# The last half batch's pair products first over 19 vectors, and eight tables gathered last in tiles of 4 tables by 32 samples

## The chip, the cores and the metric

The kernel runs on one core of one Trainium2 chip. The metric is the device time of one execution in microseconds (us); lower is better. Below, PE is TensorE, DVE is VectorE, ACT is ScalarE, POOL is GpSimd and SP is SyncE; PEld is PE's weight load.

## The reference

A recommendation model over a batch of 2048 samples, all in float32: a bottom network, 26 embedding rows a sample, the products of all pairs of the 27 vectors, and a top network.

```python
x = relu(dense @ Wb0 + bb0)            # 2048 x 13 -> 512
x = relu(x @ Wb1 + bb1)                # -> 256
d = relu(x @ Wb2 + bb2)                # -> 64
sp = emb[arange(26)[None, :], sparse_idx]      # 2048 x 26 x 64, from tables 26 x 12500 x 64
T = concatenate([sp, d[:, None, :]], axis=1)   # 27 vectors of 64
Z = einsum('bnd,bmd->bnm', T, T)
inter = Z[:, li, lj]                   # the 351 pairs below the diagonal
h = concatenate([d, inter], axis=1)    # 415
h = relu(h @ Wt0 + bt0)                # -> 512
h = relu(h @ Wt1 + bt1)                # -> 256
p = sigmoid(h @ Wt2 + bt2)             # -> 1
```

## The kernel before

The batch goes in 8 steps of 256 samples, each of two halves of 128. Of every half, 25 of the 26 tables are gathered by POOL, one indirect DMA for one table (line 307): 128 rows of 64 floats, a sample on each partition, into the tile `rows`. The 26th table is fetched row by row by SP and ACT into `fetched`, which DVE copies into `rows` (`move_fetched`). POOL gathers in table order; in the steps 0 to 6 both halves of a table follow each other, in the last step all 25 tables of half 0 come first and then all 25 of half 1. Tables are grouped in seven runs (`RUNS`, six of four and one of two), and semaphores count the landings of each run, in the last step of each run and half (`rows_landed_last`).

PE turns each table's tile (a transpose to PSUM, `ps_turn`, two buffers used in turn), so that the 64 dimensions lie on partitions. A spreading copy then puts it into `vecs_st`, where each sample's vectors lie side by side in 32 slots. In the last step (`turn_last`, line 368; `spread_last`) even runs are copied by ACT and odd runs by DVE, half 0 to partitions 0 to 63 and half 1 to 64 to 127. With all runs of a half there, PE computes the pair products, one small matmul a sample (`gram_last`, line 403): 32 stationary columns by 27 moving ones, 128 samples on four column groups of the array, all into `ps_gram`. Every float32 matmul of data shows as two records in the trace, a turn as one.

DVE turns the products in blocks of 32 by 32 so that samples lie on partitions (`turn_gram`, lines 712 and 714); ACT or DVE packs the 351 pairs out (`pack`, line 583 in the last step); PE turns them back in three tiles of 117 pairs (`turn_feat`, line 429), and a copy brings them to `feat_t` (`move_feat`, line 587). The first top layer (`top_0`: the part of d and the bias, line 440, and three tiles of pairs, line 446) sums 4 blocks of 128 outputs in PSUM; ACT clips blocks 0 and 1, DVE blocks 2 and 3. The second (`top_1_bias`, line 467; `top_1_sum`, line 477) follows, then on DVE the logit (line 738). After both halves of all steps ACT applies the sigmoid (line 644) and SP stores.

Each engine runs its own queue in the order that is written; semaphores alone order the engines among themselves. PE's order in the last step is written out by hand (`last_step`, line 523): the turns of half 0 with the top layers of step 6 between them (`land`); the products of half 0; the turns of half 1, with the turning back and the top layers of half 0 between them; the products of half 1; the d part of its first block and the bias of its second layer; turning back; the first and second top layer of half 1. DVE's and ACT's orders (lines 793 and 595) go with that. The weight rows of the first top layer are laid out on the host in the order of the pairs (`top_row_order`).

## Time and profile before

| | us |
|---|---|
| median of 3 runs | 532.41 |
| lowest to highest | 531.7 to 534.49 |
| the profiled execution, its time | 532.94 |
| its span, first to last instruction | 530.9 |
| POOL busy | 379.9 (72%) |
| PE busy | 307.7 (58%) |
| DVE busy | 245.5 (46%) |
| ACT busy | 13.8 (3%) |

The span is that of one profiled execution; its time is 2.0 us longer. Rows of the trace are in us from the span's start. A group's busy time is a sum over instructions, and an engine that is not the last to be waited for may idle at no cost; so a share of busy time over the span says little of a stage, and the rows of that stage are read instead. Durations of matmuls are modelled ends of pipelined work: of a row of several, the distance to the next row's start is the better measure of its time. "issue" is idle time in which the engine waited for nothing that the profile shows. PEclk is the granted clock of PE as a share of 2.4 GHz; it has two levels, 0.50 (1.2 GHz) and 1.00 (2.4 GHz), and a stretch's number is their mean.

### The profile page before, as it was taken

What the parts mean: (1) busy time and instruction counts of PE and PEld (TensorE: products, weight loads), DVE (VectorE), ACT (ScalarE), POOL (GpSimd) and SP (SyncE); (2) the same over time, 40 slices, a digit from 0 to 9 for tenths busy, and PEclk for the clock granted to TensorE, in tenths of its full rate; (3) what the DMA queues carried; (4) which work ended last, traced back from release to release, by engine and by line L of the source; (5) the groups of instructions that cost most, each with busy time, mean ns of one, the idle gap of its engine ahead of it and who ended that gap; (6) DMA issues with size and microseconds to landing.
All of it is one profiled execution on the core that took longest, in us unless ns stands there. A gap on an engine that the chain in (4) does not pass through costs nothing.

```text
span 530.9 us, 12271 instructions
## 1 busy us (share of the span) xinstructions
PE 307.7 (58%) x3370; PEld 228.0 (43%) x3370; DVE 245.5 (46%) x375; ACT 13.8 (3%) x23; POOL 379.9 (72%) x406
## 2 busy tenths in 40 slices
PE   3799983774372732637436274366245744489776
PEld 1233432762262621626225252365124632377665
DVE  5435766644463344545246352376254732532220
ACT  1000000000000000000000000000000000021201
POOL 5777777777777777777777777777777777777710
PEclk9998895776667655777557775669567776579587
DMA  6445424444344433443344442444334443333310
GB/s 200 39 28 30 28 30 27 30 30 29 29 30 29 28 28 28 30 29 27 29 28 28 28 30 27 29 28 28 28 28 29 28 28 27 27 28 26 29 11 1
DMA packets 19968, 16.88 MB, mean 32 GB/s; under 512 B 11683, under 2 KB 12972, under 8 KB 19897
## 3 DMA queue, kind: packets, MB, share of 16 engines
q0 software_dynamic: 12800, 13.13, 31.8%
q1 hardware_dynamic: 4378, 2.68, 4.6%
q10 hardware_dynamic: 2732, 0.51, 3.4%
q14 instruction: 47, 0.39, 0.3%
q8 instruction: 11, 0.18, 0.1%
HBM read 16.28 MB, written 0.01 MB: 31 GB/s over the span
## 4 chain that ended last, share of the span: by engine, by line
POOL 50%; issue 20%; DMA 15%; PE 9%; DVE 6%; POOLq 0%; ACT 0%; DVEq 0%; ACTq 0%
POOL rows L307 50%; DMA rows<-in_emb,idx_step 14%; PE ps_t L343 3%; DVE vecs_mv L702 3%; PE ps_turn L351 1%; PE ps_turn L365 1%; PE ps_gram L334 1%; PE ps_feat L334 1%; PE ps_t L477 1%; DMA idx_raw<-in_idx 1%; PE ps_t L446 1%; PE ps_gram L419 1%; DVE hb L659 1%; DVE vecs_st L702 0%; PE ps_feat L446 0%
## 5 line engine op out<-in xcount | busy, mean ns | idle before, releaser
L307 POOL DMA_INDIRECT rows<-in_emb,idx_step x400 | 378.3, 946 | 126.3 <-issue 123.5
L365 PE MATMUL ps_turn<-ident,rows 128*128 128x128 f32 x182 | 41.3, 370 | 146.9 <-DMA rows<-in_emb,idx_step 138.2
L702 DVE COPY vecs_st<-ps_turn 128x512 f32<-128x512 f32 (+1 forms) x49 | 46.9, 958 | 117.2 <-PE ps_turn L365 116.8
L365 PEld LDWEIGHTS ps_turn<-ident,rows 128*128 128x128 f32 x182 | 27.8, 186 | 161.0 <-issue 145.0
L702 DVE COPY vecs_mv<-ps_turn 64x512 f32<-64x512 f32 (+1 forms) x98 | 96.2, 981 | 0.7
L397 PE MATMUL ps_gram<-vecs_mv,vecs_st 128*32 128x54 f32 x1792 | 40.6, 275 | 34.6 <-DVE vecs_mv L702 20.3
L397 PEld LDWEIGHTS ps_gram<-vecs_mv,vecs_st 128*32 128x32 f32 x1792 | 37.3, 156 | 39.6 <-DVE vecs_mv L702 23.1
L477 PE MATMUL ps_t<-wt_sb,ht_t 128*128 128x256 f32 x128 | 50.4, 562 | 0.0
L712 DVE STREAM_TRANSPOSE gram_s<-ps_gram 128x864 f32<-128x864 f32 x16 | 17.3, 1082 | 51.7 <-PE ps_gram L397 41.0
L477 PEld LDWEIGHTS ps_t<-wt_sb,ht_t 128*128 128x128 f32 x128 | 34.6, 284 | 14.5 <-issue 7.8
L446 PE MATMUL ps_t<-feat_t,wt_sb 117*128 117x128 f32 x192 | 38.2, 354 | 0.6 <-ACT feat_t L587 0.6
L446 PEld LDWEIGHTS ps_t<-feat_t,wt_sb 117*128 117x128 f32 x192 | 35.5, 270 | 0.9 <-ACT feat_t L587 0.9
L343 PE MATMUL ps_t<-hb,wb_sb 128*128 128x512 f32 x64 | 31.8, 654 | 3.1 <-DVE hb L659 3.1
L446 PE MATMUL ps_feat<-feat_t,wt_sb 117*128 117x128 f32 x192 | 28.1, 285 | 0.0
L446 PEld LDWEIGHTS ps_feat<-feat_t,wt_sb 117*128 117x128 f32 x192 | 26.0, 205 | 0.0
L429 PE MATMUL ps_feat<-ident,feat 128*117 128x128 f32 x48 | 13.3, 403 | 19.3 <-DVE feat L720 17.2
L343 PEld LDWEIGHTS ps_t<-hb,wb_sb 128*128 128x128 f32 x64 | 13.3, 214 | 21.0 <-issue 16.2
L569 ACT ACTIVATE vecs_st<-ps_turn 64x512 f32<-64x512 f32 (+1 forms) x7 | 6.9, 979 | 478.0 <-PE ps_turn L381 478.0
L429 PEld LDWEIGHTS ps_feat<-ident,feat 128*117 128x117 f32 x48 | 9.1, 256 | 22.8 <-DVE feat L720 18.8
L738 DVE SCALAR_TENSOR_TENSOR ht_w<-ps_t,wt_sb 128x256 f32<-128x256 f32 x16 | 6.8, 424 | 25.0 <-PE ps_t L477 24.9
L440 PE MATMUL ps_t<-d_t,wt_sb 65*128 65x128 f32 x64 | 17.3, 365 | 0.0
L467 PE MATMUL ps_t<-bt_sb,ones 1*128 1x256 f32 x32 | 16.9, 621 | 0.0
(57 smaller groups left out, 218.9 us busy)
## 6 DMA issues: line engine op xcount, KB each, us to landing
fetched<-in_emb SPq DMA_DIRECT2D x1024, 0.2 KB
fetched<-in_emb ACTq DMA_DIRECT2D x1024, 0.2 KB
rows<-in_emb,idx_step POOLq DMA_INDIRECT x400, 3.6
wt_sb<-in_wt SPq DMA_DIRECT2D x1, 1024.0 KB
wb_sb<-in_wb SPq DMA_DIRECT2D x1, 512.0 KB
wt_sb<-in_wt SPq DMA_DIRECT2D x1, 512.0 KB
idx_raw<-in_idx SPq DMA_DIRECT2D x1, 175.0 KB, 3.2
wt_sb<-in_wt ACTq DMA_DIRECT2D x1, 128.0 KB
```

The costliest lines, as they stand in the source:

```text
L307: nc.gpsimd.indirect_dma_start(rows[:, t, h * DIM:(h + 1) * DIM], None, emb_rows, bass.IndirectOffsetOnAxis(idx_step[:, c:c + 1], 0)).then ...
L334: nc.tensor.matmul(ps_b0[m], wb0_sb[:, m * P:(m + 1) * P], x_t[:, bass.ds(c * CHUNK, CHUNK)], start=True, stop=True).then_inc(b0_summed, 1)
L343: summed = nc.tensor.matmul((ps_t0, ps_t1)[m][:, :], wb1_sb[:, k, m * P:(m + 1) * P], hb0[:, k, :], start=(k == 0), stop=(k == B0 // P - 1))
L365: turned = nc.tensor.transpose(ps_turn[r % 2][:, j, :], rows[:, first + j, :], ident[:, :])
L397: summed = nc.tensor.matmul(ps_gram[32 * v:32 * v + 32, b, g * 2 * VECS:(g + 1) * 2 * VECS], vecs_st[:, c, :], vecs_mv[:, c, :, :].rearran ...
L429: turned = nc.tensor.transpose(ps_feat[u][0:PAIR_ROWS, k, :], feat[:, u, k * PAIR_ROWS:(k + 1) * PAIR_ROWS], ident[:, :])
L440: nc.tensor.matmul(top_0_blocks(u, m // 2)[:, m % 2, :], wt0_sb[0:D_ROWS, PAIR_TILES, m * P:(m + 1) * P], d_t[:, u, :], start=True, stop=F ...
L446: summed = nc.tensor.matmul(top_0_blocks(u, m // 2)[:, m % 2, :], wt0_sb[0:PAIR_ROWS, k, m * P:(m + 1) * P], feat_t[:, u, k, :], start=Fal ...
L467: nc.tensor.matmul(ps_t1[:, 0:T1], ones[0:1, :], bt1_sb[:, :], start=True, stop=False)
L477: summed = nc.tensor.matmul(ps_t1[:, 0:T1], ht0_t[:, k, :], wt1_sb[:, k, :], start=False, stop=(k == T0 // P - 1))
L702: moved = nc.vector.tensor_copy(to, source)
L712: nc.vector.transpose(gram_s[u][:, 0:VECS * SLOTS], unit_products(VECS)).then_inc(gram_turned, 1)
```

## The change

Half 1 of the last step is split by tables. Its first 18 tables (0 to 15, 24 and 25), with d, make 19 vectors and 171 pairs, the early ones; they are gathered first (run 6, then runs 0 to 3) in 17 gathers of the old form. Tables 16 to 23 are gathered last, in eight gathers of another form: one brings 128 rows as before, but of four tables by 32 samples. These late rows are turned, copied (two operations of 128 columns where a run has two tiles) and multiplied by quarters of 32 samples: 32 matmuls of 8 moving columns for each quarter, against all 27 vectors as stationary columns.

The early pairs are packed, turned back in two tiles (86 and 85 pairs) and summed into the open sums of the first top layer, to which the d part was added in the middle of the early products. The late products are turned by one DVE transpose of 256 columns to tiles of (table, vector) by sample, turned once more by PE in two tiles, copied by ACT and DVE, and added to the same sums by eight matmuls (16 records), with the weight rows laid out for them and zeros where a pair doesn't count. The number of gathers stays 400. Two weight arrays of 512 KB are loaded more, and eight index columns, for which DVE sets the table offsets by eight small memsets at the start. The bias of the second layer moves into the middle of the early products. `LAST_RUNS` numbers the 12 runs of whole tables of the last step; half 1 has 7 to 11, and the late runs 0 to 4 come behind them.

The core of the diff; left out are the layouts of the weight rows, buffers and semaphores, and the copies of `spread_late` and `turned_late`:

```diff
+LATE = 4 * HEAD
+LATE_N = 8
+LATE_TILES = LATE_N // 4
+QUARTERS = 4
+EARLY = VECS - LATE_N
+EARLY_D = EARLY - 1
+EARLY_DELTAS = (EARLY - 1) // 2
+EARLY_PAIRS = EARLY_DELTAS * EARLY
+EARLY_TILES = [(0, (EARLY_PAIRS + 1) // 2), ((EARLY_PAIRS + 1) // 2, EARLY_PAIRS)]
+EARLY_VECS = list(range(LATE)) + list(range(LATE + LATE_N, VECS)) + list(range(LATE, LATE + LATE_N))
+LATE_RUNS = [(q, 0, LATE_TILES) for q in range(QUARTERS - 1)] + [(QUARTERS - 1, k, 1) for k in range(LATE_TILES)]
+LAST_RUNS = [(0, r) for r in range(NR)] + [(1, NR - 1)] + [(1, r) for r in range(HEAD)]
+LAST_NR = len(LAST_RUNS)
+IDX_COLS = STEPS * STEP_COLS + QUARTERS * LATE_TILES
...
+            sp.dma_start(wt0_early_sb[:, :, :], wt0_early.rearrange("k p n -> p k n")).then_inc(top_loaded, 16)
+            sp.dma_start(wt0_late_sb[:, :, :], wt0_late.rearrange("k p n -> p k n")).then_inc(top_loaded, 16)
...
-            for h in range(2):
-                for staged, lo, hi in parts:
-                    if h == 0:
-                        begin(STEPS - 1, staged, hi)
-                    for r in range(lo, hi):
-                        first = RUNS[r][0]
-                        for t in range(first, first + GATHERED[r]):
-                            gather(t, h, rows_landed_last[h][r])
+            for staged, lo, hi in parts:
+                begin(STEPS - 1, staged, hi)
+                for r in range(lo, hi):
+                    first = RUNS[r][0]
+                    for t in range(first, first + GATHERED[r]):
+                        gather(t, 0, rows_landed_last[0][r])
+            for h, r in LAST_RUNS[NR:]:
+                first = RUNS[r][0]
+                for t in range(first, first + GATHERED[r]):
+                    gather(t, h, rows_landed_last[h][r])
+            pool.wait_ge(idx_done, 6)
+            for l, (q, tile, n) in enumerate(LATE_RUNS):
+                for k in range(tile, tile + n):
+                    c = STEPS * STEP_COLS + k * QUARTERS + q
+                    nc.gpsimd.indirect_dma_start(late_rows(q, k)[:, DIM:], None, emb_rows,
+                                                 bass.IndirectOffsetOnAxis(idx_row[:, c:c + 1], 0)).then_inc(late_landed[l], 16)
...
-                pe.wait_ge(vecs_act, (NR * (h + 1) + 1) // 2)
-                pe.wait_ge(vecs_dve, i * NR + NR * (h + 1) // 2)
+                done = (NR, LAST_NR)[h]
+                pe.wait_ge(vecs_act, (done + 1) // 2)
+                pe.wait_ge(vecs_dve, i * NR + done // 2)
                 if h == 0:
                     pe.wait_ge(d_placed, STEPS)
                 else:
                     pe.wait_ge(gram_turned, i * 4 + 2)
                 part = slice(DIM * h, DIM * (h + 1))
+                n = (VECS, EARLY)[h]
                 for u in range(2):
+                    if h == 1 and u == 1:
+                        top_1_bias(i, 1)
+                        for m in range(T0 // P):
+                            top_0_d_last(m)
                     for g in range(HALF):
                         for v in range(4):
                             c = 64 * u + 16 * v + g
                             summed = nc.tensor.matmul(
-                                ps_gram[32 * v:32 * v + 32, u, g * VECS:(g + 1) * VECS],
-                                vecs_st[part, c, :], vecs_st[part, c, 0:VECS],
+                                ps_gram[32 * v:32 * v + 32, u, g * n:(g + 1) * n],
+                                vecs_st[part, c, :], vecs_st[part, c, 0:n],
                                 start=True, stop=True, tile_position=(DIM * h, 32 * v))
                 summed.then_inc(gram_summed, 1)
+            def gram_late(q):
+                if q == 0:
+                    pe.wait_ge(gram_turned, STEPS * 4)
+                done = LAST_NR + (q + 1 if q < QUARTERS - 1 else len(LATE_RUNS))
+                pe.wait_ge(vecs_act, (done + 1) // 2)
+                pe.wait_ge(vecs_dve, (STEPS - 1) * NR + done // 2)
+                part = slice(DIM, 2 * DIM)
+                u = q // 2
+                for g in range(8 * (q % 2), 8 * (q % 2) + 8):
+                    for v in range(4):
+                        c = 64 * u + 16 * v + g
+                        summed = nc.tensor.matmul(
+                            ps_gram[32 * v:32 * v + 32, u, g * LATE_N:(g + 1) * LATE_N],
+                            vecs_st[part, c, :], vecs_st[part, c, EARLY:VECS],
+                            start=True, stop=True, tile_position=(DIM, 32 * v))
+                summed.then_inc(late_summed, 1)
...
+            def turn_late_feat():
+                pe.wait_ge(late_stood, 1)
+                for k in range(LATE_TILES):
+                    turned = nc.tensor.transpose(late_blocks[k], late_s[:, k, :], ident[:, :])
+                turned.then_inc(late_turned, 1)
+            def top_0_late(m):
+                if m == 0:
+                    pe.wait_ge(late_low, 1)
+                for k in range(LATE_TILES):
+                    if m == 0 and k == 1:
+                        pe.wait_ge(late_high, 1)
+                    summed = nc.tensor.matmul(top_0_blocks_last(m // 2)[:, m % 2, :],
+                                              wt0_late_sb[:, k, m * P:(m + 1) * P],
+                                              late_t[:, k, :], start=False, stop=(m % 2 == 1 and k == LATE_TILES - 1))
+                if m % 2 == 1:
+                    summed.then_inc(t0_summed, 1)
...
+            def top_0_d_last(m):
+                if m % 2 == 0:
+                    pe.wait_ge((t0_low, t0_high)[m // 2], STEPS * 2 - 1)
+                nc.tensor.matmul(top_0_blocks_last(m // 2)[:, m % 2, :], wt0_sb[0:D_ROWS, PAIR_TILES, m * P:(m + 1) * P],
+                                 d_t[:, 1, :], start=(m % 2 == 0), stop=False)
+            def top_0_early(m):
+                if m == 0:
+                    pe.wait_ge(feat_moved, STEPS * 2)
+                for k, (lo, hi) in enumerate(EARLY_TILES):
+                    nc.tensor.matmul(top_0_blocks_last(m // 2)[:, m % 2, :], wt0_early_sb[0:hi - lo, k, m * P:(m + 1) * P],
+                                     feat_t[0:hi - lo, 1, k, :], start=False, stop=False)
+            def turn_feat_last():
+                pe.wait_ge(feat_packed, STEPS * 2)
+                for k, (lo, hi) in enumerate(EARLY_TILES):
+                    turned = nc.tensor.transpose(ps_feat[1][0:hi - lo, k, :], feat[:, 1, lo:hi], ident[:, :])
+                turned.then_inc(feat_turned, 1)
...
             def last_step():
                 i = STEPS - 1
-                land(i, lambda r: turn_last(0, r))
+                land(i, turn_last)
                 gram_last(0)
-                turn_last(1, 0)
+                turn_last(7)
+                turn_last(8)
                 turn_feat(i, 0)
-                for r in range(1, NR - 3):
-                    turn_last(1, r)
                 top_0(i, 0, blocks=range(0, 2))
-                turn_last(1, NR - 3)
+                turn_last(9)
                 top_0(i, 0, blocks=range(2, 4))
                 top_1_bias(i, 0)
-                turn_last(1, NR - 2)
+                turn_last(10)
                 top_1_sum(i, 0)
-                turn_last(1, NR - 1)
+                turn_last(11)
                 gram_last(1)
-                top_0_d(i, 1, 0)
-                top_1_bias(i, 1)
-                turn_feat(i, 1)
-                top_0(i, 1, begun=True)
+                turn_late(0)
+                turn_late(1)
+                gram_late(0)
+                gram_late(1)
+                turn_feat_last()
+                turn_late(2)
+                top_0_early(0)
+                top_0_early(1)
+                gram_late(2)
+                turn_late(3)
+                turn_late(4)
+                top_0_early(2)
+                gram_late(3)
+                top_0_early(3)
+                turn_late_feat()
+                for m in range(T0 // P):
+                    top_0_late(m)
                 top_1_sum(i, 1)
...
                 i = STEPS - 1
-                spread_last(0, 0)
+                spread_last(0)
                 place_d_last()
                 relu_top(i - 1, 0)
-                spread_last(0, 2)
+                spread_last(2)
                 relu_top(i - 1, 1)
-                spread_last(0, 4)
+                spread_last(4)
                 copy_d_last()
-                spread_last(0, 6)
+                spread_last(6)
                 pack(i, 0)
                 move_feat(i, 0)
-                spread_last(1, 1)
-                spread_last(1, 3)
+                spread_last(8)
                 relu_top(i, 0)
-                spread_last(1, 5)
+                spread_last(10)
+                spread_late(0)
                 pack(i, 1)
                 move_feat(i, 1)
-                relu_top(i, 1)
+                spread_late(2)
+                spread_late(4)
+                move_late()
+                relu_top(i, 1, top_0_blocks_last(0))
...
+            def stand_late():
+                dve.wait_ge(late_summed, QUARTERS)
+                products = ps_gram[:, :, 0:HALF * LATE_N].rearrange("p b (c v) -> p v b c", v=LATE_N)
+                nc.vector.transpose(late_s[:, :, :].rearrange("p k c -> p (k c)"), products).then_inc(late_stood, 1)
+            def move_late():
+                dve.wait_ge(late_turned, 1)
+                nc.vector.tensor_copy(late_t[:, 1, :], late_blocks[1]).then_inc(late_high, 1)
...
             def last_step():
                 i = STEPS - 1
-                spread_last(0, 1)
+                spread_last(1)
                 relu_high(i - 1, 0)
                 logit(i - 1, 0)
-                spread_last(0, 3)
+                spread_last(3)
                 relu_high(i - 1, 1)
                 logit(i - 1, 1)
                 move_fetched(i, i % 2, STEPS // 2)
-                spread_last(0, 5)
+                spread_last(5)
                 turn_gram(i, 0)
-                spread_last(1, 0)
-                spread_last(1, 2)
-                spread_last(1, 4)
+                spread_last(7)
+                spread_last(9)
                 relu_high(i, 0)
-                spread_last(1, 6)
                 logit(i, 0)
-                turn_gram(i, 1)
-                relu_high(i, 1)
+                spread_last(11)
+                turn_early()
+                spread_late(1)
+                spread_late(3)
+                stand_late()
+                move_late()
+                relu_high(i, 1, top_0_blocks_last(1))
                 logit(i, 1)
...
+            for jj in range(4):
+                for k in range(LATE_TILES):
+                    c = STEPS * STEP_COLS + k * QUARTERS
+                    nc.vector.memset(idx_base[32 * jj:32 * (jj + 1), c:c + QUARTERS], (LATE + 4 * k + jj) * VOCAB)\
+                        .then_inc(late_base_ready, 1)
...
+    late_idx = idx[:, STEPS - 1, LATE:LATE + LATE_N, 1].reshape(2, 4, 2, 8, LATE_TILES, 4)
+    late_idx = late_idx.transpose(5, 1, 3, 4, 0, 2).reshape(P, QUARTERS * LATE_TILES)
```

## Rows read from the trace of the kernel before

**Rows 1.** The page: transfer rates in 40 slices, the chain's shares, and the gathers' group.
```profile
GB/s 200 39 28 30 28 30 27 30 30 29 29 30 29 28 28 28 30 29 27 29 28 28 28 30 27 29 28 28 28 28 29 28 28 27 27 28 26 29 11 1
...
POOL 50%; issue 20%; DMA 15%; PE 9%; DVE 6%; POOLq 0%; ACT 0%; DVEq 0%; ACTq 0%
...
L307 POOL DMA_INDIRECT rows<-in_emb,idx_step x400 | 378.3, 946 | 126.3 <-issue 123.5
```

**Rows 2.** The chain that ended last, from 440 us: start, length, engine and line.
```profile
504.69 3.37 DMA rows<-in_emb,idx_step
...
511.43 1.64 PE ps_gram L419 x102
513.07 2.00 issue
...
528.22 0.42 DVE ht_w L738
```

**Rows 3.** Timeline of POOL at its end: start, length, engine, line, operation, tiles.
```profile
505.93 0.94 POOL L307 DMA_INDIRECT rows<-in_emb,idx_step  x1 [0.30 <-issue]
```

**Rows 4.** Stretches: length, busy (count) of PE, PEld, DVE, ACT, POOL, PEclk, DMA.
```profile
498.10:508.10 10.00, 9.00 (x49) 8.11 (x47) 2.52 (x3) 2.47 (x3) 6.64 (x8) 0.65 0.33 29
511.40:516.40 5.00, 2.97 (x257) 2.83 (x257) 0.42 (x3) 0.00 (x0) 0.00 (x0) 0.89 0.03 7
516.40:520.40 4.00, 2.80 (x7) 1.54 (x7) 1.56 (x2) 1.31 (x2) 0.00 (x0) 0.50 0.00 0
520.40:525.50 5.10, 5.07 (x23) 5.07 (x24) 0.00 (x0) 0.38 (x1) 0.00 (x0) 0.50 0.00 0
```

**Rows 5.** Timeline of PE in the last step's end (matmuls; count behind x).
```profile
493.64 0.33 PE L419 MATMUL ps_gram<-vecs_st 64*32 64x27 f32 x9 [1.53 <-issue]
...
500.92 1.49 PE L446 MATMUL ps_t<-feat_t,wt_sb 117*128 117x128 f32 x6
502.20 0.63 PE L440 MATMUL ps_t<-d_t,wt_sb 65*128 65x128 f32 x2
...
505.12 0.83 PE L446 MATMUL ps_feat<-feat_t,wt_sb 117*128 117x128 f32 x6
505.79 0.39 PE L440 MATMUL ps_feat<-d_t,wt_sb 65*128 65x128 f32 x2
...
506.77 0.69 PE L467 MATMUL ps_t<-bt_sb,ones 1*128 1x256 f32 x2
508.10 0.66 PE L381 MATMUL ps_turn<-ident,rows 128*128 128x128 f32 x4 [0.63 <-DMA rows<-in_emb,idx_step]
508.59 1.89 PE L477 MATMUL ps_t<-wt_sb,ht_t 128*128 128x256 f32 x8
...
518.87 0.99 PE L429 MATMUL ps_feat<-ident,feat 128*117 128x128 f32 x3 [0.66 <-ACT feat L583]
```

**Rows 6.** Timeline of DVE and ACT in the same stretch.
```profile
487.53 0.59 ACT L569 ACTIVATE vecs_st<-ps_turn 64x256 f32<-64x256 f32 x1 [2.30 <-PE ps_turn L381]
...
494.04 1.08 DVE L712 STREAM_TRANSPOSE gram_s<-ps_gram 128x864 f32<-128x864 f32 x1 [6.11 <-PE ps_gram L419]
495.05 0.57 DVE L714 STREAM_TRANSPOSE gram_s<-ps_gram 128x416 f32<-128x416 f32 x1
...
497.57 0.49 ACT L587 ACTIVATE feat_t<-ps_feat 117x384 f32<-117x384 f32 x1 [1.08 <-PE ps_feat L429]
...
508.79 1.05 ACT L569 ACTIVATE vecs_st<-ps_turn 64x512 f32<-64x512 f32 x1 [4.26 <-PE ps_turn L381]
```

**Rows 7.** Timeline of PE in step 6: a second top layer.
```profile
443.46 3.73 PE L477 MATMUL ps_t<-wt_sb,ht_t 128*128 128x256 f32 x8
```

**Rows 8.** DMA queues from 508.5 to 517: packets, MB, share of 16 engines.
```profile
q8 instruction: 2, 0.03, 1.5%
```

**Rows 9.** Start of DVE, and the copies of fetched rows: min/median/max ns, first and last.
```profile
4.25 0.19 DVE L819 TENSOR_SCALAR idx_neg<-idx_raw 128x50 int32<-128x50 int32 x1 [3.19 <-DMA idx_raw<-in_idx]
...
L696 DVE COPY rows<-fetched x8: 202/211/350, 84.4 to 486.8; 128x128 f32<-128x128 f32 x8
```

More of the change, by code:

```diff
@@ L452, in top_0 @@
-            def top_0(i, u, blocks=range(T0 // P), begun=False):
-                for m in blocks:
-                    if m > 0 or not begun:
-                        top_0_d(i, u, m)
+            def top_0(i, u, blocks=range(T0 // P)):
+                for m in blocks:
+                    if m == 0 and u == 0:
+                        pe.wait_ge(d_copied, i + 1)
+                    if m == 0 and u == 1:
+                        pe.wait_ge(t0_low, i * 2 + 1)
+                    nc.tensor.matmul(top_0_blocks(u, m // 2)[:, m % 2, :], wt0_sb[0:D_ROWS, PAIR_TILES, m * P:(m + 1) * P],
+                                     d_t[:, u, :], start=True, stop=False)
@@ L457, in top_0 @@
                     if m == 0:
                         pe.wait_ge(feat_moved, i * 2 + u + 1)
-                    top_0_pairs(i, u, m)
+                    for k in range(PAIR_TILES):
+                        summed = nc.tensor.matmul(top_0_blocks(u, m // 2)[:, m % 2, :],
+                                                  wt0_sb[0:PAIR_ROWS, k, m * P:(m + 1) * P],
+                                                  feat_t[:, u, k, :], start=False, stop=(k == PAIR_TILES - 1))
+                    if m % 2 == 1:
+                        summed.then_inc(t0_summed, 1)
```

158 lines of the change are left out of this document (114 added, 44 removed).

## Prediction

> **What bounds the kernel now.** I read the page first. The chain that ended last lies for half of the span on POOL, which issues 400 gathers one after the other, and for most of the rest on the issue time between them [rows 1]. So over most of the run the time is 400 gathers times their beat, and the change leaves their number as it is: the last half batch still has 25, 17 of whole runs and eight late ones. Only what lies behind them can move. So next I read the chain of waits from 504 us on: the 24th gather of the last half, issued at 504.69, is turned at 508.10; the 25th is issued at 505.93 and over at 506.87, which by the same time to landing puts its rows at about 509.3 [rows 2, 3]. From 508.10 to the end are 22.8 us. They are one chain: the last turns, the products (511.43), the two transposes of the pairs, packing, turning back, the first top layer, the second, the logit at 528.22 and 2.7 us of logit, sigmoid, store and end [rows 2]. The change wants most of it done before the last rows land.
>
> The reader should then ask whether PE is free before 508.10, since that is where the work is to go. The stretches with their granted clock answer it: PE is busy 9.00 of the 10.00 us before 508.1, with the turns and the top layers of the first half [rows 4]. It waited for the landing at 508.10 only 0.63 us [rows 5]. So the gathers and PE end the chain nearly together, and taking the gathers off it uncovers PE. From here on my sum is PE's own queue.
>
> **The change, part by part.** Up to the first half's products nothing on PE's path differs; they end at 493.97 (a piece of 0.33 us from 493.64) [rows 5]. The pack, the turning and the copy into feat_t then end at 497.57 + 0.49 = 498.06 as before [rows 6].
>
> *To the start of the last half's products.* Before, all of runs 0 to 3 were turned ahead of the first top layer, and runs 4 to 6 around it. Now two runs (7 and 8 in the new count) come first, and the layer starts as soon as feat_t is there, at 498.06, not about 500.9. A product shows as two records. Six of 128 columns go from 500.92 to 502.20, 0.213 us each, at the 1.2 GHz level, and from 505.12 to 505.79, 0.112 each, at 2.4 GHz [rows 5]. So: 14 records of the low half with 0.2 to start 3.2; run 9's four turns, a record each, at the low level 0.86; the high half, 16 records at the high level, 1.8; bias 0.6, run 10 0.5 and the second layer 1.7 (the pieces from 506.77, 508.10 and 508.59 without the ends that the next one covers [rows 5]): 506.7. Run 11's copy begins 0.69 after its turns begin (508.10 to 508.79) and takes 1.05 [rows 5, 6]: products at 508.5, 2.9 us ahead of 511.43. Bounds: 508.2 if the clock rises sooner; 512.9 if it stays at 1.2 GHz to there (3.73 us, not 1.89, for the second layer [rows 5, 7], and 1.6, 0.6 and 0.4 for the high half, bias and turns).
>
> *The products.* 256 records as before. Narrower ones (19 columns, not 27) save nothing: 172 came in 1.64 us, 9.5 ns each, and four column groups run at once [rows 2]. So 2.4 us. Into their middle come the bias (0.6) and four d products (8 records, 0.9), which before lay in idle time behind them. There is one more term: in both of before's product blocks PE stood still, 1.53 and 2.00 us, for nothing that the profile shows [rows 2, 5], and the only transfers from 508.5 to 517 are two instruction packets [rows 8]. I take it as straight-line code that PE consumes faster than it arrives; 1.5 us of other work in the middle gives it time, so I take 1.0, between 0 and 2.0. Together 4.9: DVE can begin its transposes at 513.4.
>
> The Trainium skill (Runtime: NRT & Kernel Launch, section Instruction fetch mechanics) says that the sequencer streams code in blocks of 256 instructions and that crossing a block is "mostly hidden". By that the term would be nothing and the sum here 1.0 lower; the two pauses above say it is not hidden in a run of such small products.
>
> *The early pairs and the late products.* The transposes shrink from 864 and 416 columns (1.08 and 0.57 us) to 608 and 288; at 1.14 ns a column 0.79 and 0.42 [rows 6]: 514.55. The late products of quarter 0 wait for them, since they overwrite the same PSUM, and behind that wait the early turning stands in PE's queue. The late copies in front of them are two of 128 columns each on ACT, and on DVE; by 256 columns in 0.59 and 512 in 1.05 [rows 6] some 0.35 each, covered by the transposes on ACT and ending at about 515.3 on DVE. Four late groups have 64 records each, 256 in all: the program gains one whole product block of code. 0.6 for each group, and 1.0 once more for code that has not come (bounds 0 and 4.0): quarters 0 and 1 end at 516.75. Packing 171 columns is hidden beside them.
>
> Then on PE's path, at the 1.2 GHz level that before had from 516.4 to 525.5 [rows 4]: turning of two early tiles 0.81 (before three, 0.99 busy [rows 5]), copy of 256 columns 0.36 with 0.05 around it: 517.95. Early sums of blocks 0 and 1, 8 records with a start, 1.9; quarter 2 0.55; two single turns 0.43; block 2 0.85; quarter 3 0.55: 522.25. DVE's late transpose, 256 columns, 0.27 + 0.39, and block 3 (0.85) beside it: 523.1. Two turns 0.86, copies of 128 columns on ACT and DVE with waits 0.3: 524.25. Late sums, 16 records, 3.6: 527.85. The second layer lies between 1.9 and 3.7; I take 2.2, since before's clock had risen after 5.07 busy of 5.10 us [rows 4] and late sums are as dense: 530.05, where before had 528.22. End 2.72: 532.8, 1.9 over before's 530.9.
>
> *What costs nothing.* Eight memsets stand in DVE's queue ahead of the indices; DVE waits 3.19 us there for idx_raw [rows 9], and at 0.19 each, as the small operation behind them [rows 9], they fit. Uncovered they would put up to 1.6 us before the first gather. Two more weight loads (1 MB) stand in SP's queue ahead of wt1 and the fetched rows: some 5 us at the 200 GB/s of the first slice [rows 1], while the fetched rows are first read at 84.4 [rows 9]. POOL's new wait, for indices that DVE writes at the very start, holds nothing, though the eight late gathers stand behind it. The last gather lands at 509.3, its turn comes at about 521: the gathers have 12 us to spare.
>
> **The rivals.** *A, the tail runs at 2.4 GHz.* For it: the level rose within before's dense top layer. Against it: the stretch of products and waits had 0.89, the next ones 0.50 [rows 4], and the new tail begins with the same small products and waits. Price: early turns 0.3, blocks 0 and 1 0.95, turns and block 2 0.65, late turns 0.35, late sums 1.7, second layer 0.3: 4.2 less, 530.1; with no pause for code 528.1. The Trainium skill (TensorE: Matmul & The Clock Gate, section What's actually happening) has the low level as the default that activity releases, which speaks against A as the rows do.
>
> *B, the pauses come in full.* Slower. Place: the early and the late products, which together have twice the instructions of one of before's blocks. Price: 2.0 for the early block and for each of quarters 0 and 2, and one in part: 4 more than I count, 538.3. It decides from 0.8 us of pause beyond my 2.0. For it: 1.53 and 2.00 in the only two such blocks. Against: the late groups come in bursts of 64 with waits between, in which code can arrive.
>
> *C, PE has room after all* and the landing stays the bound: behind 509.3 turn, copy, late products, transpose, turns, copies, late sums and the end are about 11 us: 520.5, so 522.0. Against it stands all that PE has to do before.
>
> **How the numbers follow.** The profiled run took 532.94 us with a span of 530.9, so 1.9 more makes 534.8; the median of before's runs is 0.53 below that run, so I predict 534.3 against 532.41. The forecast has 0.5, with its own range 531.5 to 536.5; A 0.2, B 0.25, C 0.05. For 8 in 10 the range reaches from a little below A's first price to most of B: 529.5 to 537.3. A measurement of this kernel tells about 0.5% from no change, 529.75 to 535.07. Faster: C, 0.12 of A, 0.03 of the forecast, 0.2. Slower: 0.23 of B and 0.09 of the forecast, 0.32. Same: 0.48.
>
> **What would show it.** Right: no wait of PE for a DMA behind the first half's products; the last half's products begin between 508 and 510; a pause marked issue in them and one in the late products; late sums at the granted clock 0.50; the logit near 530. Wrong: late sums at 1.00 (A), pauses over 3 us in sum (B), or PE waiting for the last rows (C). My sum is weakest in the clock and in the pauses, both read from one execution.

## The result: slower by 1.1%, and the profile after

The changed kernel takes 538.82 us (median of 4 runs, 537.76 to 540.17) against 532.4 (4 runs, 531.7 to 534.49) for the kernel before on the same chip: a ratio of 1.0107, with a 95% interval of 1.0061 to 1.0152 (5.7 us by the ratio, 6.4 by the medians). On another occasion it gave 538.05 (6 runs) against 532.78 (23 runs), 1.0095, 1.0061 to 1.0129. The forecast of 534.3 with a range up to 537.3 was wrong: too low by 4.5 us, and its likeliest class, no difference, did not come.

The profiled execution took 537.76 us with a span of 536.0. Its page, span and the chain's shares by engine, against [rows 1], and from POOL's timeline the last gather, against [rows 3]:

```profile
span 536.0 us, 12828 instructions
...
POOL 57%; issue 22%; PE 12%; DMA 6%; DVE 2%; ACT 0%; POOLq 0%; DVEq 0%; ACTq 0%
```
```profile
505.48 0.94 POOL L427 DMA_INDIRECT rows<-in_emb,idx_row  x1 [0.30 <-issue]
```

The 400 gathers have the same beat, and the last of them starts 0.45 us earlier. What follows is PE's queue from the last step's end on (start, length, line, operation, count behind x, idle before), the answer to [rows 2, 5]:

```profile
492.76 0.33 PE L539 MATMUL ps_gram<-vecs_st 64*32 64x27 f32 x9 [1.16 <-issue]
...
506.98 0.60 PE L482 MATMUL ps_turn<-ident,rows 128*128 128x128 f32 x4
508.76 1.26 PE L539 MATMUL ps_gram<-vecs_st 64*32 64x19 f32 x128 [1.18 <-issue]
509.95 1.01 PE L639 MATMUL ps_t<-bt_sb,ones 1*128 1x256 f32 x2
510.89 1.22 PE L616 MATMUL ps_t<-d_t,wt_sb 65*128 65x128 f32 x4
511.90 1.06 PE L616 MATMUL ps_feat<-d_t,wt_sb 65*128 65x128 f32 x4
512.89 1.91 PE L539 MATMUL ps_gram<-vecs_st 64*32 64x19 f32 x128
514.74 1.11 PE L495 MATMUL ps_turn<-ident,rows 128*128 128x128 f32 x4
516.16 2.05 PE L558 MATMUL ps_gram<-vecs_st 64*32 64x8 f32 x128 [0.31 <-DVE gram_s L933]
518.14 0.65 PE L631 MATMUL ps_feat<-ident,feat 128*86 128x128 f32 x2
518.59 0.63 PE L495 MATMUL ps_turn<-ident,rows 128*128 128x128 f32 x2
519.27 2.08 PE L624 MATMUL ps_t<-feat_t,wt_early_sb 86*128 86x128 f32 x8
521.27 1.04 PE L558 MATMUL ps_gram<-vecs_st 64*32 64x8 f32 x64
522.24 0.69 PE L495 MATMUL ps_turn<-ident,rows 128*128 128x128 f32 x2
...
526.70 2.07 PE L578 MATMUL ps_t<-late_t,wt_late_sb 128*128 128x128 f32 x8 [0.37 <-ACT late_t L761]
...
530.27 2.10 PE L649 MATMUL ps_t<-wt_sb,ht_t 128*128 128x256 f32 x8
```

Two things are to be seen. No wait of PE for a DMA is left: the wait for the landing at 508.10 [rows 5] is gone, and the products (L539) begin at 508.76 instead of 511.43 [rows 2]. (The 1.18 us ahead of them, marked issue, is no such wait: in DVE's timeline the copy of run 11, which the products need, goes from 507.64 to 508.66.) And of the 21.5 us from there to the second layer PE stands still for 0.7 in all; the rest is work, at this clock (stretch, length, busy and count of PE, PEld, DVE, ACT, POOL, PEclk, then DMA), against [rows 4]:

```profile
508.70:510.20 1.50, 1.44 (x129) 1.44 (x130) 0.00 (x0) 0.00 (x0) 0.00 (x0) 1.00 0.06 11
510.20:514.90 4.70, 4.70 (x139) 3.79 (x139) 0.03 (x1) 0.00 (x0) 0.00 (x0) 0.50 0.01 3
514.90:526.60 11.70, 11.07 (x284) 9.37 (x284) 2.84 (x7) 2.71 (x8) 0.00 (x0) 0.50 0.01 3
526.60:532.40 5.80, 5.67 (x24) 5.05 (x24) 0.48 (x2) 0.43 (x2) 0.00 (x0) 0.65 0.00 0
```

The granted clock falls 1.4 us into the products and stays at 1.2 GHz until about 530.6, when the late sums are over. The logit, in DVE's timeline, comes 4.2 us later than before [rows 2], and the store, in SP's, 4.2 us later too:

```profile
514.87 0.82 DVE L931 STREAM_TRANSPOSE gram_s<-ps_gram 128x608 f32<-128x608 f32 x1 [6.21 <-PE ps_gram L539]
...
532.40 0.42 DVE L958 SCALAR_TENSOR_TENSOR ht_w<-ps_t,wt_sb 128x256 f32<-128x256 f32 x1 [1.46 <-PE ps_t L649]
```
```profile
533.25 0.39 SPq L373 DMA_DIRECT2D out<-probs  x1
```

From the logit to the end of the span are 3.6 us, where before had 2.7. So the change moves the products 2.7 us forward, and loses 6.9 us between them and the logit, and 0.9 behind it.

### The profile page after: what moved, and what is told of

The parts are those of the page before. It is cut to its first block, busy times and chain, and to the rows that moved or that the text cites. A ratio compares the mean times of both kernels' runs of the same rounds, so it can differ in the third digit from the quotient of the medians.

```text
span 536.0 us, 12828 instructions
## 1 busy us (share of the span) xinstructions
PE 312.4 (58%) x3635; PEld 230.9 (43%) x3635; DVE 247.0 (46%) x387; ACT 14.2 (3%) x28; POOL 380.1 (71%) x406
## 4 chain that ended last, share of the span: by engine, by line
POOL 57%; issue 22%; PE 12%; DMA 6%; DVE 2%; ACT 0%; POOLq 0%; DVEq 0%; ACTq 0%
POOL rows L399 57%; DMA rows<-in_emb,idx_step 5%; PE ps_t L649 1%; PE ps_gram L539 1%; PE ps_t L606 1%; PE ps_turn L482 1%; PE ps_gram L511 1%; PE ps_feat L606 1%; DVE vecs_mv L897 1%; PE ps_gram L558 1%; DMA idx_raw<-in_idx 1%; PE ps_t L639 1%; PE ps_turn L466 0%; PE ps_t L624 0%; PE ps_t L578 0%
## 5 line engine op out<-in xcount | busy, mean ns | idle before, releaser
L399 POOL DMA_INDIRECT rows<-in_emb,idx_step x392 | 370.9, 946 | 123.2 <-issue 122.9
L511 PEld LDWEIGHTS ps_gram<-vecs_mv,vecs_st 128*32 128x32 f32 x1792 | 36.5, 152 | 36.8 <-DVE vecs_mv L897 21.5
L923 DVE STREAM_TRANSPOSE gram_s<-ps_gram 128x864 f32<-128x864 f32 x15 | 16.2, 1083 | 44.0 <-PE ps_gram L511 38.3
L606 PE MATMUL ps_t<-feat_t,wt_sb 117*128 117x128 f32 x180 | 32.9, 333 | 0.2 <-ACT feat_t L780 0.2
L606 PEld LDWEIGHTS ps_t<-feat_t,wt_sb 117*128 117x128 f32 x180 | 30.8, 251 | 0.4 <-ACT feat_t L780 0.4
L606 PE MATMUL ps_feat<-feat_t,wt_sb 117*128 117x128 f32 x180 | 25.7, 280 | 0.0
L606 PEld LDWEIGHTS ps_feat<-feat_t,wt_sb 117*128 117x128 f32 x180 | 23.3, 197 | 0.0
L588 PE MATMUL ps_feat<-ident,feat 128*117 128x128 f32 x45 | 11.8, 386 | 17.9 <-DVE feat L939 16.8
L751 ACT ACTIVATE vecs_st<-ps_turn 64x512 f32<-64x512 f32 (+1 forms) x6 | 5.8, 969 | 476.8 <-PE ps_turn L482 476.8
L588 PEld LDWEIGHTS ps_feat<-ident,feat 128*117 128x117 f32 x45 | 8.0, 239 | 20.6 <-DVE feat L939 18.4
L435 PE MATMUL ps_gram<-x_t,wb_sb 13*128 13x512 f32 (+1 forms) x16 | 9.7, 733 | 10.3 <-DMA wb_sb<-in_wb 10.3
```

What stands on the lines that cost most here:

```text
L399: nc.gpsimd.indirect_dma_start(rows[:, t, h * DIM:(h + 1) * DIM], None, emb_rows, bass.IndirectOffsetOnAxis(idx_step[:, c:c + 1], 0)).then ...
L435: nc.tensor.matmul(ps_b0[m], wb0_sb[:, m * P:(m + 1) * P], x_t[:, bass.ds(c * CHUNK, CHUNK)], start=True, stop=True).then_inc(b0_summed, 1)
L511: summed = nc.tensor.matmul(ps_gram[32 * v:32 * v + 32, b, g * 2 * VECS:(g + 1) * 2 * VECS], vecs_st[:, c, :], vecs_mv[:, c, :, :].rearran ...
L588: turned = nc.tensor.transpose(ps_feat[u][0:PAIR_ROWS, k, :], feat[:, u, k * PAIR_ROWS:(k + 1) * PAIR_ROWS], ident[:, :])
L606: summed = nc.tensor.matmul(top_0_blocks(u, m // 2)[:, m % 2, :], wt0_sb[0:PAIR_ROWS, k, m * P:(m + 1) * P], feat_t[:, u, k, :], start=Fal ...
L923: nc.vector.transpose(gram_s[u][:, 0:VECS * SLOTS], unit_products(VECS)).then_inc(gram_turned, 1)
```

## The experiments

The theory after the result: the tail is bound by PE (P), its products are slow because their beat is that of the low clock (W), and pauses, which it puts down to code that has not come, take what a faster clock gives (code). Rivals: the late gathers still hold the end (G), and the added loads and memsets cost something at the start (S).

**e1, the late gathers taken away.** In the changed kernel:

```diff
-                    nc.gpsimd.indirect_dma_start(late_rows(q, k)[:, DIM:], None, emb_rows,
-                                                 bass.IndirectOffsetOnAxis(idx_row[:, c:c + 1], 0)).then_inc(late_landed[l], 16)
+                    pool.sem_inc(late_landed[l], 16)
```

> The changed kernel without its eight late gathers (POOL only counts their semaphores up; the late rows hold what the first half left there, so the late pairs are wrong). Theory P (PE's own queue ends the chain, the rows landed 10 us before they are turned): the time stays that of the changed kernel, 537.5 to 540.2 us. Rival G (the new form of gather, four tables by 32 samples, or its landing is what costs): POOL ends 10 us sooner and the time falls by 4 to 10 us, to 529 to 535.

Measured: 537.89 us (10 runs), 1.0065 (1.0037 to 1.0094) to the kernel before. POOL's last gather starts at 495.1, 10.4 us sooner, and PE's timeline doesn't move forward:

```profile
509.79 1.26 PE L538 MATMUL ps_gram<-vecs_st 64*32 64x19 f32 x128 [1.18 <-issue]
...
517.69 1.45 PE L557 MATMUL ps_gram<-vecs_st 64*32 64x8 f32 x90 [0.37 <-issue]
```

G falls by the trace: in neither kernel does PE wait for a DMA in the tail, and with gathers that end 10.4 us sooner its products begin no earlier. The times alone would leave room: the ratio is 0.3 to 0.4% below those of the changed kernel, within the intervals.

**e2, four of 32 late products in each quarter.**

```diff
-                for g in range(8 * (q % 2), 8 * (q % 2) + 8):
+                for g in range(8 * (q % 2) + 7, 8 * (q % 2) + 8):
```

> The changed kernel with 4 of the 32 late products of each quarter (16 matmuls, 32 records, where there were 128 and 256; the late pairs of the other samples are left out). Theory P with the beat that the changed kernel's profile shows (64 records in about 1.0 us at the granted clock 0.50): 224 records less at 15 ns, 3.4 us less, 534.5 to 536.5. Rival G: no change, 537.5 to 540.2. Rival F (what costs is code that does not arrive): 448 instructions less also take pauses away, so the fall would be over 5 us, to 533 or less.

Measured: 534.55 us (10 runs), 1.0028 (1.0006 to 1.0051), 3.5 us less than the 538.05 of the changed kernel (3.3 less than e1 beside it). In PE's timeline a quarter's late products shrink to 8 records and the late sums (L578) begin 3.4 us sooner than in the first profile of the changed kernel:

```profile
519.35 0.29 PE L558 MATMUL ps_gram<-vecs_st 64*32 64x8 f32 x8
...
523.28 2.07 PE L578 MATMUL ps_t<-late_t,wt_late_sb 128*128 128x128 f32 x8 [0.37 <-ACT late_t L761]
```

By the times 224 records carry 3.5 us, 15.6 ns each. In the traces 0.8 of the 3.4 us lie before the late products; from the early transposes on DVE to the late sums it is 2.6 us less than in the first profile and 3.4 less than in the second (9.2 against 11.8 and 12.6). So nearly all of these records are on the path, at 12 to 15 ns, more than my 9.5.

**e3, the kernel before with the change's start:** two more weight loads of 512 KB, for which the top layers wait too (16 * 7 for 16 * 5), and eight memsets.

```diff
+            sp.dma_start(more_sb[:, 0:2, :], wt0.rearrange("k p n -> p k n")[:, 0:2, :]).then_inc(top_loaded, 16)
+            sp.dma_start(more_sb[:, 2:4, :], wt0.rearrange("k p n -> p k n")[:, 2:4, :]).then_inc(top_loaded, 16)
...
+                    nc.vector.memset(more_idx[32 * jj:32 * (jj + 1), 4 * k:4 * k + 4], (4 * k + jj) * VOCAB)
```

> The kernel before with the new start alone: two more weight loads of 512 KB in SP's queue and eight small memsets in DVE's queue ahead of the indices; nothing else differs. Theory P: the time of before, 531.5 to 534. Rival S (the start costs): a part of the 6.4 us shows here, 534.5 to 539.

Measured: 534.05 us (10 runs), 1.001 (0.9987 to 1.0033). No cost that can be told from none (up to 0.3% isn't excluded); and in the changed kernel the last gather starts no later than before. S falls.

**The changed kernel again,** unchanged, beside the next one on the same chip.

> The changed kernel once more, beside the others of this call. All theories: 537 to 540 us, 1.0 to 1.2% over before. Its profile is the second of this kernel: theory P says the rows landed long before they are turned, the late groups take 1.0 us where the granted clock is 0.50 and 0.65 to 0.75 where it is 1.00, and the store's end takes 0.7 us more than in before, as in the three profiles with this code so far.

Measured: 538.05 us, the second result above. Its profile has what the first had not, a pause in each kind of product block (PE's timeline):

```profile
509.18 0.69 PE L639 MATMUL ps_t<-bt_sb,ones 1*128 1x256 f32 x2
...
510.89 0.55 PE L539 MATMUL ps_gram<-vecs_st 64*32 64x19 f32 x43
511.80 1.37 PE L539 MATMUL ps_gram<-vecs_st 64*32 64x19 f32 x85 [0.36 <-issue]
...
515.87 1.44 PE L558 MATMUL ps_gram<-vecs_st 64*32 64x8 f32 x90 [0.64 <-issue]
```

It also differs in the clock, which here stayed at 2.4 GHz to 511.7, 3.7 us into the products, so that the bias and the d products between their halves took 1.71 us (509.18 to 510.89), not 2.94. Its span is 534.5.

**e4, the changed kernel with PE's waits filled,** so that the clock might stay up: 14 extra matmuls of 128 columns into PSUM that nothing reads (11 of them are shown).

```diff
+            def keep(n, to):
+                for _ in range(n):
+                    nc.tensor.matmul(to, ident[:, :], ident[:, :], start=True, stop=True)
...
+                keep(5, ps_feat[1][:, 3, :])
                 gram_last(1)
...
+                keep(4, ps_feat[1][:, 3, :])
                 gram_late(0)
+                keep(2, ps_feat[1][:, 3, :])
                 gram_late(1)
```

> The changed kernel with 14 matmuls more of 128 columns (28 records, into PSUM that nothing reads), placed where PE waits in the tail: before the early products 5, before the late quarter 0 4, before quarter 1 2, and one each before the early sums, the late turns and the late sums. Theory P with the clock as half of the cause: if the granted clock stays at 1.00 through the tail, the d products, late groups, early and late sums shrink by 1 + 2 + 1.5 + 1.6 us, and the time falls by 4 to 6 us, to 533 to 535; if the clock falls all the same, it is 538.5 to 542. Rival F (code): late groups stay at 1.0 us even where the granted clock is 1.00, and the fall is under 3 us.

Measured: 537.25 us (7 runs), 1.0084 (1.0058 to 1.011), an interval that overlaps the unfilled kernel's, and not the 4 to 6 us less that I had expected if the clock stayed up. It did stay up, to 523.3 (same columns as the stretches above), and the pauses grew (PE's timeline):

```profile
502.80:508.00 5.20, 5.14 (x34) 4.24 (x32) 1.91 (x4) 1.05 (x1) 3.13 (x4) 1.00 0.15 26
508.00:513.00 5.00, 4.66 (x270) 4.11 (x271) 0.26 (x1) 0.00 (x0) 0.00 (x0) 1.00 0.03 7
513.00:520.00 7.00, 5.81 (x221) 5.13 (x219) 1.52 (x4) 2.11 (x6) 0.00 (x0) 1.00 0.01 2
```
```profile
511.69 0.99 PE L539 MATMUL ps_gram<-vecs_st 64*32 64x19 f32 x95 [0.29 <-issue]
...
515.61 0.55 PE L558 MATMUL ps_gram<-vecs_st 64*32 64x8 f32 x44 [1.16 <-issue]
...
516.73 0.72 PE L558 MATMUL ps_gram<-vecs_st 64*32 64x8 f32 x64
517.38 0.42 PE L631 MATMUL ps_feat<-ident,feat 128*86 128x128 f32 x2
...
523.07 0.24 PE L558 MATMUL ps_gram<-vecs_st 64*32 64x8 f32 x7 [1.44 <-issue]
```

A group of 64 late records takes 0.65 us to the next row's start (516.73 to 517.38), not 0.97 (521.27 to 522.24 in the changed kernel's timeline). From the products' start to the second layer are 20.0 us instead of 21.5 and 21.1 in the two profiles of the changed kernel. Row by row, the work of the kernel itself is some 5.3 us shorter than in the first profile (1.4 in the products, the rest in bias, d products, turns and sums). Of that, 0.29 + 1.16 + 1.44 us go into pauses and 0.9 into those extra matmuls that fill no wait. So the clock alone is not what the change lacked.

**e5, the kernel before with the change's order alone:** the first half's top layers begin after two runs of turns, not four, and end ahead of the turns of the last three runs; ACT and DVE take their ReLUs and the logit that much earlier. No early and late pairs.

```diff
                 turn_last(1, 0)
+                turn_last(1, 1)
                 turn_feat(i, 0)
-                for r in range(1, NR - 3):
-                    turn_last(1, r)
                 top_0(i, 0, blocks=range(0, 2))
-                turn_last(1, NR - 3)
+                turn_last(1, 2)
...
-                turn_last(1, NR - 1)
+                turn_last(1, 4)
+                turn_last(1, 5)
+                turn_last(1, 6)
                 gram_last(1)
```

> The kernel before with one part of the change alone: the first half's first top layer starts behind two runs of turns, not four, and its second layer behind four, as in the changed kernel; 27 vectors, all gathers and products as before. Theory P (both the landing and PE bound before, within 1 us of each other): the products start at about 510.4 instead of 511.4, where the last landing now bounds them, and the time falls by 0.5 to 1.5 us, to within 0.3% of before. Rival O (the order alone is worth the 2.9 us that the prediction gave it): 2.5 to 3 us less than before.

Measured: 530.71 us (12 runs), 0.9963 (0.9946 to 0.9981), 2.0 us less, between the 0.5 to 1.5 of P and the 2.5 to 3 of O. The products begin at 509.56 instead of 511.43 (PE's timeline), with the same pause in them:

```profile
509.56 1.64 PE L419 MATMUL ps_gram<-vecs_st 64*32 64x27 f32 x172 [0.73 <-issue]
513.43 1.38 PE L419 MATMUL ps_gram<-vecs_st 64*32 64x27 f32 x84 [2.23 <-issue]
```

The rows overstate it somewhat, since POOL's last gather started 1.1 us earlier in this execution (504.79); the 2.0 us rest on the runs. So one part of the change is worth 2.0 us by itself. If it is worth as much in the changed kernel, the split into early and late pairs costs 7 to 8 us by the ratios, not 5 or 6.

**e6, the kernel before with PE's waits filled:** 17 extra matmuls, four ahead of turn_last(1, 5), four ahead of gram_last(1), six ahead of turn_feat(i, 1), three behind it, with the same `keep`.

> The kernel before with 17 matmuls more of 128 columns where PE waits in the tail: 4 ahead of the last but one run's turns, 4 ahead of the last products, 6 and 3 ahead of and behind the last turning back; into PSUM that nothing reads. If the clock is what the tail loses: the granted clock stays at 1.00 from 505 us to the end, turning back and the first top layer take 3 us less, and the time falls by 2 to 3.5 us (ratio 0.994 to 0.996). If it does not hold, or if a product block's pause for code eats it: within 1 us of before.

Measured: 531.5 us (12 runs), 0.9972 (0.9953 to 0.9992), between the two cases expected. The clock fell all the same, at 514.8, but rose again at 521.6 instead of 525.5. The few waits of before's tail are worth filling, by some 1.5 us. The pause in the products (PE's timeline):

```profile
511.20 1.51 PE L419 MATMUL ps_gram<-vecs_st 64*32 64x27 f32 x156
515.28 1.59 PE L419 MATMUL ps_gram<-vecs_st 64*32 64x27 f32 x100 [2.56 <-issue]
```

It moved by exactly what was put ahead of it. It stands behind 172 records in before, e3, e5 and e7, and behind 156 here, where eight extra matmuls, 16 records, lie ahead. In the changed kernel it stands behind 43 of the second half's records (second profile, e1, e2), and behind 33 in e4, with ten extra records ahead. So it belongs to a place in PE's code, and not to a time or a place in the data.

**e8, both together:** the order of the one, the filling of the other (six matmuls ahead of turn_last(1, 5), then 4, 6 and 3).

> Both at once on the kernel before: the earlier start of the first half's top layers, and 19 more matmuls where PE waits (6 ahead of the last two runs' turns, 4, 6 and 3 as in the one above). Theory P: the two gains add up, 3 to 4.5 us less than before (ratio 0.991 to 0.995). If the landing bounds the products and the clock holds without it, no more than the filled one alone.

Measured: 530.09 us (7 runs), 0.9933 (0.9907 to 0.9959), the lowest median of this case. Its profiled execution had a worse start of the tail (a pause of 2.51 us in the first half's products, which end at 496.6), yet its span is 531.0: from the products on, the clock is 1.00 except from 519.3 to 522.7 (PE's timeline):

```profile
513.45 1.48 PE L419 MATMUL ps_gram<-vecs_st 64*32 64x27 f32 x152
516.86 1.07 PE L419 MATMUL ps_gram<-vecs_st 64*32 64x27 f32 x104 [1.94 <-issue]
```

By the ratios the two gains add up (2.0 and 1.5 against 3.6 us; by the medians 2.1 and 1.3 against 2.7), within their intervals. The pause stays, behind 152 records, with 20 extra ones ahead of it.

**e9, eight stationary columns for the late products,** not 32: what of their beat is the load of the weights?

```diff
-                            ps_gram[32 * v:32 * v + 32, u, g * LATE_N:(g + 1) * LATE_N],
-                            vecs_st[part, c, :], vecs_st[part, c, EARLY:VECS],
+                            ps_gram[32 * v:32 * v + LATE_N, u, g * LATE_N:(g + 1) * LATE_N],
+                            vecs_st[part, c, EARLY:VECS], vecs_st[part, c, EARLY:VECS],
```

> The changed kernel with the late products' stationary operand cut from 32 columns to the 8 late vectors (8 by 8 instead of 32 by 8, so the late pairs with early vectors are left out); as many instructions, the same order and waits. Theory W (the beat of the small products at the lower clock is set by loading the 32 stationary columns, so the moving columns don't count): 64 records fall from 1.0 us to 0.5 or 0.6 at the granted clock 0.50, the time falls by 1 to 2 us, to 536 to 537. Theory N (a fixed cost per instruction): 1.0 us stays, 537 to 539.5.

Measured: 538.55 us (4 runs), 1.0092 (1.0057 to 1.0127). In PE's timeline, at the granted clock 0.50:

```profile
517.35 1.48 PE L558 MATMUL ps_gram<-vecs_st 64*8 64x8 f32 x128 [0.31 <-DVE gram_s L933]
...
521.89 0.67 PE L558 MATMUL ps_gram<-vecs_st 64*8 64x8 f32 x64
522.50 0.69 PE L495 MATMUL ps_turn<-ident,rows 128*128 128x128 f32 x2
```

64 records now take 0.61 us to the next row instead of 0.97, and the late products to the second layer 12.8 us (517.35 to 530.15) instead of 14.1. The total doesn't show it: in this execution the products began 1.1 us later, and the second layer ran slower (2.69 us, not 2.10). W is right in the trace; that it is worth its 1.3 us in the total isn't shown, and the total lies in the range of N.

**e7, longer code on ACT and DVE** in the kernel before (10 and 14 one-column instructions), for the late end of the store.

> The kernel before with ten activations of one column on ACT and 14 memsets of one column on DVE more, in idle time of the last step, so that the code of these two engines is about as much longer as in the changed kernel; the time of before. If the late end of the store (2.6 to 2.9 us from its issue to the span's end in five profiles with the changed code, 1.9 in five with that of before) comes from where the code of ACT or DVE crosses into its next block, it is 2.6 or more here; if it is another engine's code or something else, it stays 1.9.

Measured: one run, 530.87 us, span 529.0. The store is issued at 527.16, and the end follows 1.8 us later, as before. In this run, code of that length on these two engines didn't delay the store.

## Why the prediction was wrong

The mechanism was right. I forecast that the gathers would have time to spare and that PE would bound the tail: PE waits for no DMA, and in e1 gathers that end 10.4 us sooner gain nothing in its timeline. The step that failed is the price of the small products in that tail, the beat of 9.5 ns a record, read at 2.4 GHz and used where the clock was 1.2 GHz: the late groups took 0.97 us each where I had 0.6. A second step, the end behind the logit, was 0.9 us too short. Term by term:

- *Start of the products:* 508.5 predicted, 508.76 measured. Two errors cancel in it. The first half's products ended 0.9 sooner than before's in this execution (493.0; their pause was 1.16, not 1.53), and the top layer was 1.1 slower, because the clock rose at 503.4, in the last of its blocks, not after the low half. Beside the path I misread the landing: I put before's last rows at 509.3, but [rows 8] has no packet of rows from 508.5 on. In the changed kernel none moves after 508.0, 14 us ahead of the last late turns (522.24), not 12.
- *The product block:* 4.9 predicted, 6.1 measured (508.76 to 514.87). Here the failed step begins: "172 came in 1.64 us, 9.5 ns each". The first 128 records took 1.19 us to the next row, 9.3 ns, as that says; the second 128 took 1.85, 14.5 ns, at 0.50. The bias and the d products, priced at 1.5 from rows at 2.4 GHz, took 2.94 (509.95 to 512.89). Against that the pause of 1.0 that I had set wasn't there in this execution, and was 0.36 in the second. There, with the higher clock in most of it, the block took 5.2 (507.99 to 513.21), so that this term failed in one profile and nearly held in the other.
- *From the early transposes to the logit:* 16.65 predicted, 17.5 measured. The step that failed is again the beat, "0.6 for each group": 0.97 to 0.99 each, 1.6 us more over four (I had 0.55 for the last two). In the second profile the groups cost nearly the same, and this stretch took 17.8 us. Here too the pause of 1.0 that I had added didn't show (0.64 in the second profile). The early sums (2.0, 1.9 predicted for the first eight records), the late sums (3.57 to the second layer, 3.6 predicted) and the second layer (2.1, 2.2 predicted) came nearly as priced.
- *The end:* 2.72 taken over from before, 3.6 measured (3.5 in the second profile). That step was no argument but a copy; its cause stays open (below).

So 2.35 us at the logit and 0.9 behind it make the span 536.0 instead of 532.8. The rest of the 4.5 is the choice of the run: I took 0.5 off, since before's median lies below its profiled run, whereas the changed kernel's median lies 1.06 above its own; 0.3 go off, since this execution took 1.8 us more than its span, not 2.0.

The row that had the right price stood beside the one I took. In before's PE timeline the last half's products are two rows, of 172 and 84 records (the 172 of the prediction comes from here; the chain in [rows 2], which it names, counts 102):

```profile
511.43 1.64 PE L419 MATMUL ps_gram<-vecs_st 64*32 64x27 f32 x172 [0.73 <-issue]
515.07 1.27 PE L419 MATMUL ps_gram<-vecs_st 64*32 64x27 f32 x84 [2.00 <-issue]
516.27 0.79 PE L440 MATMUL ps_t<-d_t,wt_sb 65*128 65x128 f32 x2
```

The 84 behind the pause came in 1.2 us (515.07 to 516.27), 14 ns and more each; the granted clock falls to 0.50 at 515.3, and the stretch from 516.4 on is at 0.50 [rows 4]. I had two beats, called the first one the beat of a product, and then said of the same tail that it runs at the low level. That was inconsistent: the sums were priced at 1.2 GHz and the products between them at 2.4. With 14.5 ns for the second half of the early products and for the late ones, and 2.9 for bias and d products, the same sum gives 532.8 + 0.6 + 1.3 + 1.4 = 536.1, where 536.0 was measured; that it fits so well owes something to the pauses that I set and that didn't come, against the end that I set too short, and the 2.9 is from the first profile alone.

Of the rivals, A did not come: the clock was 0.50 for 20 us. C did not come: PE waits for no landing. B gave nearly the measured time (538.3) for a reason that the trace doesn't show: 0 and 1.0 us of pauses in the two profiles, not 6. What it had right is that the pauses are a limit at the high level: in e4 they were 2.9 us. They stand at fixed places of PE's code, and in before instruction packets are the only transfers around them [rows 8]; that PE waits there for code which hasn't come is inferred from that, and no run tests it alone. The two are one trade. At the low level PE needs 14 to 15 ns a record and stands still for 0 to 0.6 us; at the high level it needs 9 to 10 and then stands still for longer. Either way 512 records cost 7 to 8 us (512 x 14.5 ns = 7.4, or 512 x 9.5 ns + 2.9 = 7.8), and the change made 256 new ones.

The Trainium skill (Runtime: NRT & Kernel Launch, section Instruction fetch mechanics) calls the cost of the next block of code "mostly hidden". If the pauses are that, the traces disagree for these products: 1.16 to 2.56 us in one place, in the kernel before, in e4, e5, e6 and e8.

Where the expected gain went: the early start is real, 2.0 us by e5. Without seven eighths of the late products 3.5 us of what the split costs are gone (e2). The rest, by the rows and not by a run of its own, is what they bring with them: the bias and d products that no longer lie in idle time, 16 records of late sums behind them, and the late end.

## What to carry to other kernels

Before work is taken off a transfer's path, ask what the engine behind it does in that time: where it is busy nine tenths of it, more and smaller pieces of the same work lengthen the chain even if the transfer is free. Price a small matmul by its records and by the clock that the sum assumes for its stretch, and read the beat from rows at that clock. Try the order of a change without its extra instructions: here that alone made the kernel faster, and some extra matmuls in PE's waits a little more.

## What the runs showed of the hardware

- **A small product's time falls with its stationary columns.** At 0.50 a record with 32 stationary columns takes 14.5 ns with 19 moving columns (the second 128 of the changed kernel) and 15.2 with 8 (64 in 0.97); with 8 stationary columns and 8 moving it takes 9.5 (64 in 0.61). The Trainium skill (TensorE: Matmul & The Clock Gate, section LDWEIGHTS (loading the stationary operand)) has the time of the load go with the number of columns of the weights. The trace agrees in direction: the loads' records have a median of 153 ns with 32 columns and of 87 with 8, at 0.50; the beat falls by over a third, not to a fourth.
- **Where the clock fell.** In the changed kernel PE was busy 1.44 of 1.50 us with such products when the granted clock fell from 2.4 to 1.2 GHz at 510.2; they followed an idle time of 1.18. In the second profile it fell at 511.7, 3.7 us into them. In e4, with matmuls of 128 columns in that idle time, it stayed at 1.00 through the same products, to 523.3. What let it fall isn't shown.
- **The pause in a run of small products has a fixed place in PE's code.** It comes 16 or 20 records earlier when 16 or 20 records more are put ahead of it (172, 156 and 152 in before, e6 and e8), and it lasts 1.9 to 2.6 us there.
- **The end of the kernel isn't fixed.** In all six profiles with the changed kernel's code the span ends 2.5 to 3.0 us behind the store's issue, in all six with the code of before 1.8 to 1.9. Queues and the store's issue from 533.3 on in the changed kernel (packets, MB, share; KB, us to landing), then from 529.1 on in before:

```profile
q1 hardware_dynamic: 144, 0.01, 3.4%
q14 instruction: 1, 0.01, 1.1%
...
out<-probs SPq DMA_DIRECT2D x1, 8.0 KB, 2.3
```
```profile
q1 hardware_dynamic: 144, 0.01, 5.1%
...
out<-probs SPq DMA_DIRECT2D x1, 8.0 KB, 1.5
```

An instruction packet falls between the store and the end of the span in the one and not in the other, and so it is in all six profiles of each kind; the store lands 0.8 us later. That this packet is the cause is argued, not shown; whose code it is, e3 (loads in SP's queue) and e7 (ACT, DVE) didn't settle.
